# First residual addition ahead of VectorE's twelfth sum; second mixture in 39 slots with the next slot's rows fetched first

### What is the reference?

```python
def _L0_attn_ref(x, ...):                       # 4 layers, x is (1, 4096, 256)
    def _attention(x, aw, ab, pw, pb):
        q, k, v = jnp.split((x @ aw + ab).reshape(B, S, H, 3 * HD), 3, axis=-1)
        qk = _hamilton(_to_quaternion(q), _to_quaternion(k))
        qkv_p = _hamilton(qk, _to_quaternion(v))     # quaternion: x, diff along S, roll along H, cos
        out = ifftn(fftn(qkv_p) * _spectral_filter(S)).real
        a = out[..., 0] * (1.0 + 0.1 * _modulation(S))
        return a.reshape(B, S, E) @ pw + pb
    def _layer(x, p):
        x = x + _attention(_layernorm(x, ln1w, ln1b), aw, ab, pw, pb)
        h = _layernorm(x, ln2w, ln2b)
        h = jax.nn.gelu(h @ fw + fb, approximate=False) @ mw + mb
        return x + h
...
def _L1_ffn_ref(x, Wr, br, ln_g, ln_b, W1, b1, W2, b2):     # 8 experts, one for each token
    probs = softmax(xt @ Wr + br); gates = max(probs); idx = argmax(probs)
    xn = layernorm(xt) * ln_g + ln_b
    y = relu(xn @ W1[idx] + b1[idx]) @ W2[idx] + b2[idx]
    return y * gates
...
x = L0_attn_x
x = x + _L0_attn_ref(_layernorm(x), ...)
x = x + _L0_ffn_ref(_layernorm(x), ...)         # mixture of 8 experts, one matrix each
x = x + _L1_attn_ref(_layernorm(x), ...)        # gated projection
x = x + _L1_ffn_ref(_layernorm(x), ...)         # the second mixture
```

### What does the change do?

In the attention step the two additions of chunk n-2 to the residual and the statistics of that chunk change places with sums 12 and 13: additions, sum 12, statistics, sum 13. The second mixture has 39 slots instead of 40; 4096 tokens in 32 tiles over 8 experts fill at most 39. SyncE's loop over slots becomes a straight list, in which the rows of slot n+1 are asked for before the rest of slot n.

```diff
--- before.py
+++ after.py
@@ -29,7 +29,7 @@
 MC = D1 // P
 XW = 2 * EH * F
 PAY = 2 * E + 4
-SLOTS = NT + NX
+SLOTS = NT + NX - 1
 I32 = mybir.dt.int32
 F32R = mybir.dt.float32r
 HW1 = H + 1
@@ -789,12 +789,12 @@
                     dve.wait_ge(s["roll_in2"], 48 * n)
                 op(10, acc, k0, v2, mul)
                 op(11, tot, tot, tm[:, :, :], minus)
-                op(12, acc, acc, None, plus, 4)
-                op(13, acc, acc, None, plus, 5)
                 add(n - 2, 0, "back_pe", "res1")
                 add(n - 2, 1, "back_pe", "res1")
+                op(12, acc, acc, None, plus, 4)
                 if on(n - 2):
                     stats(n - 2, 2)
+                op(13, acc, acc, None, plus, 5)
                 op(14, acc, acc, None, minus, 6)
                 if on(g):
                     dve.wait_ge(s["roll_in0"], 48 * n)
@@ -940,10 +940,10 @@
 
             for n in range(-1, 4):
                 step(n, n % 2, n // 2)
-            with eng.Fori(2, SLOTS // 2 - 1) as pair:
+            with eng.Fori(2, SLOTS // 2) as pair:
                 for b in range(2):
                     step(2 * pair + b, b, pair)
-            for n in range(SLOTS - 2, SLOTS + 1):
+            for n in range(SLOTS // 2 * 2, SLOTS + 1):
                 step(n, n % 2, n // 2)
 
         block = ctx.enter_context(nc.Block())
@@ -990,22 +990,20 @@
                 sp.wait_ge(s["w_in"], 32 * (e + 1))
             sp.dma_start(b2, d["L1_ffn_b2"].rearrange("x e -> (x e)").partition_broadcast(P)).then_inc(s["b2_in"], 16)
 
-            def fetch(n, b, first):
-                if not first:
-                    sp.wait_ge(s["xs_pe"], n - 1)
-                    sp.sem_inc(s["held3"], 1)
-                sp.dma_start(in_n[b], order[bass.ds(P * n, P), 0:E]).then_inc(s[f"n_in{b}"], 16)
-                if not first:
-                    sp.wait_ge(s["y_dve"], n - 1)
-                    sp.sem_inc(s["held3"], 1)
-                sp.dma_start(in_r[b], order[bass.ds(P * n, P), E:PAY]).then_inc(s[f"r_in{b}"], 16)
+            def fetch_rows(n):
+                after(sp, s["xs_pe"], n - 1)
+                sp.dma_start(in_n[n % 2], order[P * n:P * n + P, 0:E]).then_inc(s[f"n_in{n % 2}"], 16)
+
+            def fetch_rest(n):
+                after(sp, s["y_dve"], n - 1)
+                sp.dma_start(in_r[n % 2], order[P * n:P * n + P, E:PAY]).then_inc(s[f"r_in{n % 2}"], 16)
 
             sp.wait_ge(s["sent"], 16 * NT)
-            fetch(0, 0, True)
-            fetch(1, 1, True)
-            with sp.Fori(1, SLOTS // 2) as pair:
-                for b in range(2):
-                    fetch(2 * pair + b, b, False)
+            fetch_rows(0)
+            for n in range(SLOTS):
+                if n + 1 < SLOTS:
+                    fetch_rows(n + 1)
+                fetch_rest(n)
 
         @block.tensor
         def _(pe):
@@ -1352,7 +1350,7 @@
 
             slots(pool, step)
             for b in range(2):
-                pool.wait_ge(s[f"out{b}"], 16 * (SLOTS // 2))
+                pool.wait_ge(s[f"out{b}"], 16 * ((SLOTS + 1 - b) // 2))
 
         @block.vector
         def _(dve):
```

### Where does the old version spend its time?

One profiled execution on the slowest core, in us unless ns is written; L12 is line 12 of the kernel. 1 busy time (PEld: TensorE's weight loads), 2 busy tenths in 40 slices (PEclk: granted clock), 3 DMA queues, 4 the chain that ended last, 5 costly groups with the idle time before them and its releaser, 6 DMA issues. The chain is left out here.

```text
span 2687.1 us, 29472 instructions
## 1 busy us (share of the span) xinstructions
PE 2348.2 (87%) x9260; PEld 1703.0 (63%) x9261; DVE 1715.0 (64%) x2667; ACT 1169.2 (44%) x2005; POOL 1384.6 (52%) x1023
## 2 busy tenths in 40 slices
PE   4578999999999999999999998869998996299997
PEld 3245766766766666666666666767776785166665
DVE  3787788778788788788788788165775433022222
ACT  4445555556565565565565553230002331133332
POOL 2776767766767766767767766051123221511111
PEclk9679999999999999999999999957998986699999
DMA  5211212221212121111121111040001001621111
GB/s 162 79 51 40 71 40 67 63 71 48 70 52 62 57 79 53 58 59 55 32 71 56 32 40 32 12 112 0 1 1 63 1 1 63 232 90 47 46 45 27
DMA packets 106414, 150.42 MB, mean 56 GB/s; under 512 B 30076, under 2 KB 64048, under 8 KB 105520
## 3 DMA queue, kind: packets, MB, share of 16 engines
q1 hardware_dynamic: 99632, 127.80, 16.0%
q0 software_dynamic: 6656, 21.05, 2.1%
HBM read 83.46 MB, written 26.62 MB: 41 GB/s over the span
## 5 line engine op out<-in xcount | busy, mean ns | idle before, releaser
L420 PE MATMUL bank<-mp_w,hid 128*128 128x256 f32 x2048 | 452.3, 379 | 0.0
L420 PEld LDWEIGHTS bank<-mp_w,hid 128*128 128x128 f32 x2048 | 388.7, 190 | 54.4
L341 PE MATMUL bank<-xt,at_w 128*128 128x512 f32 x768 | 375.1, 629 | 44.1 <-DVE cosv L673 41.3
L747 DVE TENSOR_TENSOR double<-double,tu 128x1024 f32<-128x1024 f32 x320 | 392.4, 1226 | 18.5 <-DVE double L747 1.4
L468 ACT ACTIVATE cosv<-bank,bt 128x512 f32<-128x512 f32 x192 | 130.4, 679 | 392.4 <-PE bank L341 379.4
L341 PEld LDWEIGHTS bank<-xt,at_w 128*128 128x128 f32 x768 | 147.6, 199 | 229.5 <-issue 142.5
L531 ACT ACTIVATE hid<-bank,fcb 128x512 f32<-128x512 f32 x256 | 173.4, 689 | 171.1 <-PE bank L401 170.4
L399 PE MATMUL bank<-xt_hi,fc_hi 128*128 128x512 f32 x512 | 223.0, 436 | 18.5 <-ACT hid L531 9.7
L688 DVE TENSOR_TENSOR x<-x,bank 128x512 f32<-128x512 f32 x128 | 84.7, 682 | 241.0 <-PE bank L420 237.4
L401 PE MATMUL bank<-xt_hi,fc_lo 128*128 128x512 f32 x512 | 208.0, 406 | 0.0
L400 PE MATMUL bank<-xt_lo,fc_hi 128*128 128x512 f32 x512 | 208.0, 406 | 0.0
(11 more groups left out here) (223 smaller groups left out, 5243.2 us busy)
## 6 DMA issues: line engine op xcount, KB each, us to landing
rol<-ring SPq DMA_DIRECT2D x96, 448.0 KB, 3.4
filt<-c_filter SPq DMA_DIRECT2D x32, 512.0 KB, 4.0
order<-c_fill SPq DMA_DIRECT2D x40, 258.0 KB, 3.2
arena<-L_ffn_W SPq DMA_DIRECT2D x8, 1024.0 KB, 6.3
arena<-L_ffn_W POOLq DMA_DIRECT2D x8, 1024.0 KB, 6.9
rol<-ring SPq DMA_DIRECT2D x192, 32.0 KB, 3.0
rows<-order SPq DMA_DIRECT2D x40, 130.0 KB, 2.1
rows<-order SPq DMA_DIRECT2D x40, 128.0 KB, 2.2
```

Source lines behind the costliest of these rows:

```text
L341: mm = pe.matmul(C[i % 2], at_w[:, k, j, P * e:P * e + P], xt1[:, k, :], start=(k == 0), stop=(k == EH - 1))
L420: mm = pe.matmul(D[b][:, t * E:(t + 1) * E], hid[:, f, at:at + P], mp_w[:, f, :], start=False, stop=(t == 1 and f == FC - 1))
L747: V.tensor_tensor(o, i0, i1, f).then_inc(s["ham_step"], 1)
```

### How long did it take before?

| what | value |
|---|---|
| time, median of 3 (lowest to highest) | 2691.64 us (2688.36 to 2692.04) |
| profiled execution: its time, its span | 2688.84 us, 2687.1 us |
| mean granted TensorE clock, share of full speed | 0.926 |
| busy PE, DVE, ACT, POOL | 2348.2, 1715.0, 1169.2, 1384.6 us |
| one attention step, from the first fc matmul (1206.12) to that of the next (1256.36) | 50.24 us |
| PE waits for rows fetched (L1151), from 2400 to 2660 us | 4.1 us, 15 times, longest 0.4 us |
| first fetch on the chain behind the first slot's result, at 2349.36 us | 5.90 us |

### What was expected?

TensorE was taken to set the pace in the attention layers and to be nearly full in the second mixture. Gains 62 + 8 + 8 + 7 = 85 us off 2691.6 gave 2607 us, 8 times in 10 between 2585 and 2642.

### Faster or slower?

New time over old: 0.9676, so faster.

| what | before | after |
|---|---|---|
| time, median (lowest to highest) | 2691.84 us (2688.36 to 2693.2) | 2604.82 us (2600.65 to 2606.31) |
| ratio, 95% interval | | 0.9676 (0.9659 to 0.9693) |
| span of the profiled execution | 2687.1 us | 2602.5 us |
| last scatter issue that the chain of waits shows ahead of the second mixture, start | 2322.12 us | 2260.09 us |
| from there to the end of the span | 365.0 us | 342.4 us |

The change is worth 87 us. The two traces place it: 62 us are gained before the second mixture and 22.6 us in it.

What follows compares the result with a forecast made beforehand.

Steps and rivals of the forecast that it cites:

- The wait before the transposes: Attention steps: with the additions first, nearly all of TensorE's 1.95 us wait goes, 32 steps, 62 us.
- A clock that stays up: Attention, after the wait: eight or so matmuls at 0.63 us for 0.39 us in under half the steps; 8 us counted.
- GpSimd's later products eat slack only: Attention: products 8 and 9 on GpSimd start later, as sum 13 is later by 1.3 us and more; no cost expected.
- One slot fewer: Second mixture, TensorE nearly full at 8.34 us a slot: dropping one slot gains 8 us.
- Rows fetched ahead: Second mixture: earlier rows remove 4.1 us of waits in steady slots and some 3.5 us at the third slot; 7 us.
- The way to the other side: Attention: held-up GpSimd products and normalisation lose 42 us over 32 steps, slots return 15, giving 2718 us; slower given 0.03.

### Why the prediction came out: the right cause, two sizes that were off and one step that failed

The prediction was 2607 us and the kernel took 2604.8 us. The main cause of the gain is as forecast. In each attention step TensorE's transposes waited for two additions to the residual on VectorE, which stood behind two sums that nobody was waiting for. With the additions first that wait fell from 63.0 us to 5.7 us. The attention edit alone gained 63.5 us and the slot edits alone 23.8 us of the 87 us. But that the sum came within 2 us is luck: two terms were too small by some 20 us together, and some 16 us were given back by a step that it had put at nothing.

- *The wait before the transposes, forecast 62 us.* 57.3 us of it went. Right. (The first half of the fc matmuls ended at 1213.01 by the trace and not at 1212.9, which changes nothing.)
- *A clock that stays up, forecast 8 us.* The busy time of the fc matmuls fell by 24 us for the same number of matmuls, some 20 us of elapsed time since matmuls overlap, so this was sized at less than half. The slip is in its own working: eight matmuls, each 0.24 us longer, in 13 of 32 steps (it said under half) are 25 us and not 10. In some steps before, matmuls took 0.63 us for 0.39 us after the wait of 2.0 us, and the mean granted clock from 250 to 1550 us was 0.98; after it was 0.99. With one sum left ahead of the additions, waits of some 0.7 us stayed and the matmuls were as fast as with none.
- *GpSimd's later products eat slack only.* The prediction had GpSimd start its last two products later and expected no cost. This step failed. Delayed by the statistics and the later sum 13, GpSimd's products of the next chunk run on into VectorE's first sum, which reads both operands from SBUF. That sum went from 1536 to 2095 ns in the mean, and the qkv matmuls behind it wait 57.2 us for 41.3 us: 15.9 us given back. Two runs showed it to be the meeting and not the load on either engine: with the statistics behind sum 13 the product got in just ahead of the sum in most steps, and the kernel took 2636.6 us; with that product held until the sum was done, and nothing else changed, it took 2584.2 us. The Trainium skill, "SBUF — State Buffer", section "Who interferes with whom", says that a VectorE instruction with two SBUF inputs contends with a GpSimd instruction that reads SBUF, and that the lock is exclusive; the trace agrees: a sum that takes 1.22 us undisturbed and started 0.23 us after the start of a product of 2.35 us took 3.21 us.
- *One slot fewer, 8 us.* With 39 slots and the old list of fetches the kernel gained 9.9 us, between 6 and 13. Right.
- *Rows fetched ahead, 7 us.* With 39 slots and the new list of fetches the gain was 23.8 us, so this term is 23.8 - 9.9 = 14 us. The straight list in place of the loop is in it, and was not run apart from the order. The term was read from the row in which matmuls wait for the rows, 4.1 us in 31 slots. The weight loads of the same transposes had their own row with 28.3 us, and the slot became shorter by 0.36 us, three times the 0.13 us that the matmuls' row showed.
- *The way to the other side: sum 12 and the statistics hold up the rest of the list, every step gets longer by 1.3 us, and the time is 2718 us.* It did not happen: VectorE still waits about 3.0 us a step for TensorE before its late addition, 87.5 us in 29 waits.

The attention's ledger by the traces: 57.3 (transposes) + 24.0 (fc busy) - 15.9 (qkv's waits) - 3.4 (one wait of the bias fold, 5.1 to 8.5 us) = 62.0 us, and the next stages start 62 us earlier. Ends of matmuls are modelled, and of the 24.0 us only some 20 are elapsed time, so this is bookkeeping that fits and no measurement of each term. The steps say the same more directly: a steady step without slow matmuls took 48.6 us, lost a wait of 2.0 us, got 0.4 us of waiting before qkv, and takes 46.9 us; the steps with slow matmuls, 50.2 us, are gone. With one sum left ahead of the additions 14 us were lost; 19.0 - 11.6 = 7.4 us of them stand in the two waits, and the rest was not traced in full.

### What carries over to other kernels?

In a list that an engine works in order, put first what the bottleneck engine waits for, and look there for operations whose result nobody needs yet; then ask what the moved ones free or delay on a third engine. A product on GpSimd that drifts by a microsecond can cost 30 to 50 us over 32 steps where it meets a VectorE operation that reads two SBUF tiles, so fix its place with a wait of its own, and do not trust slack. When TensorE waits for data that it loads as weights, read the weight load's row as well as the matmul's.

### What did the runs show of the hardware?

- VectorE and GpSimd operations that both read two SBUF tiles did not share time, they took turns by the whole instruction: a 1.22 us sum took 1.88 us when it came 0.8 us before a product's end, and 3.21 us when it came just behind a product's start. Another VectorE operation of the kind, of `ring` and `cosv`, took 3.01 us when it came 0.26 us behind a product's start. A sum with one operand in PSUM kept its 1.22 us beside the same products.
- Starting GpSimd's work about 1 us earlier, by a move in VectorE's list, made the kernel 32 us slower, and making it wait 1.26 us in each step made it 52 us faster.
- A wait of TensorE of about 2.0 us in each step went with a granted clock of 0.98 and with matmuls of 0.63 us for 0.39 us in some steps only, at a granted clock of 0.57 in one such stretch; at another step with the same 2.01 us of waiting they took 0.40 us, at 1.00. Behind waits of 0.5 to 1.0 us at the same place the fc matmuls took 0.39 or 0.40 us from the second on. Which of the long waits the clock answers to was not found.
